# Windowed attention stack: which engine copies the own-key blocks, and where v's first half and the row maxima stand

### What does this kernel compute?

```python
def local_attention(q, k, v):          # each window of 32 queries sees its own and the previous 32 keys
    bk2, bv2 = look(bk), look(bv)      # previous block, own block
    sim = einsum('bhwid,bhwjd->bhwij', bq, bk2) * 8.0
    attn = softmax(where(mask, -max, sim), -1)
    return einsum('bhwij,bhwjd->bhwid', attn, bv2)

def attn_layer(x, Wqkv, qs, ksc, Wo):
    q, k, v = split(x @ Wqkv, 3)
    q, k = l2norm(q) * qs, l2norm(k) * ksc     # then the rotary tables on both
    return local_attention(q, k, v) @ Wo

def ffn_layer(x, g, bln, W1, b1, W2, b2):
    a, gate = split((layernorm(x) * g + bln) @ W1 + b1, 2)
    return a * gelu(gate) @ W2 + b2

for i in range(6):
    x = attn_layer(shift_tokens(x), ...) + x
    x = ffn_layer(shift_tokens(x), ...) + x
```

### What was edited?

On TensorE, `project_v(m, 0)` goes from ahead of the turn of k of slot m-1 to behind the projection of k of slot m. On ScalarE, `v_copy(m, 0)` goes from ahead of `turned_out(m - 1, 1)` to behind the squares of k, and the copy of window 2 is left out. `COPIED` is the number of own-key blocks that ScalarE copies: with 2, SyncE's loop `range(COPIED, P // W)` moves windows 2 and 3. On VectorE, `maxima(m - 1)` goes behind `normalise(m, 1)`, and so also behind `gate_bias`, where there is one.

```diff
--- before.py
+++ after.py
@@ -497,7 +497,7 @@
 
         band_moved = [sem(f"band_moved{par}") for par in range(2)]
 
-        COPIED = 3
+        COPIED = 2
         MOVED = 16 * (2 * (P // W) - 1 - COPIED)
         v_prev_moved = [sem(f"v_prev_moved{par}") for par in range(2)]
         diag_moved = [sem(f"diag_moved{par}") for par in range(2)]
@@ -712,14 +712,13 @@
                         project_qk(m, 0)
                     if tail:
                         attn_out(m - 3)
-                    if head:
-                        project_v(m, 0)
                     if scores:
                         turn(m - 1, 1)
                     if tail:
                         centred(m - 3)
                     if head:
                         project_qk(m, 1)
+                        project_v(m, 0)
                     if tail:
                         variance(m - 3)
                     if scores:
@@ -827,7 +826,6 @@
                     if head:
                         squares(m, 0)
                         norms(m, 0)
-                        v_copy(m, 0)
                     if live(m - 1):
                         turned_out(m - 1, 1)
                     if tail:
@@ -836,10 +834,9 @@
                         own_bands(m - 2, (0, 1))
                     if head:
                         squares(m, 1)
+                        v_copy(m, 0)
                     if tail:
                         rstds(m - 3)
-                    if live(m - 2):
-                        own_bands(m - 2, (2,))
                     if head:
                         norms(m, 1)
                     if tail:
@@ -975,12 +972,12 @@
                         sum_squares(m, 1)
                     if tail:
                         scale_centred(m - 3)
-                    if live(m - 1):
-                        maxima(m - 1)
                     if tail and (m - 3) % TILES == 0:
                         gate_bias(m - 3)
                     if head:
                         normalise(m, 1)
+                    if live(m - 1):
+                        maxima(m - 1)
                     if tail and (m - 3) % TILES == 0:
                         up_bias(m - 3)
                     if tail:

```

### What did one profiled run look like?

How to read it: one execution, slowest core, us unless ns; L and a number is a source line. 1 busy time by engine, 2 the same in 40 slices (tenths; PEclk the granted TensorE clock), 3 DMA queues, 4 the chain that set the end, 5 groups by cost and what they waited for, 6 DMA issues and landing times. The chain is left out here.

```text
span 580.8 us, 15612 instructions; the slowest of 8 cores (571.1 to 580.8 us)
## 1 busy us (share of the span) xinstructions
PE 500.1 (86%) x6194; PEld 352.5 (61%) x6218; DVE 433.3 (75%) x669; ACT 412.2 (71%) x777; POOL 374.4 (64%) x265
## 2 busy tenths in 40 slices
PE   4686799999999999999999999999996764688875
PEld 3433466777677776767677776667665653444453
DVE  3656788889888888888888887878885227467843
ACT  3244678898888889888888988778985442366663
POOL 3058887877877797787778777768772105266440
PEclk9889899999999999999999999999999685556678
DMA  5910000421125212242015311220111104000000
GB/s 136 299 68 2 24 24 19 112 62 29 31 63 152 46 26 70 50 136 58 22 52 127 91 28 28 62 60 21 29 34 27 27 4 142 1 1 2 1 1 9
DMA packets 31610, 31.62 MB, mean 54 GB/s; under 512 B 15793, under 2 KB 24498, under 8 KB 30770
## 3 DMA queue, kind: packets, MB, share of 16 engines
q1 hardware_dynamic: 31538, 30.62, 19.9%
HBM read 20.64 MB, written 0.13 MB: 36 GB/s over the span
## 5 line engine op out<-in xcount | busy, mean ns | idle before, releaser
L1019 POOL TENSOR_TENSOR wa_qks<-wa_qkn,wa_tab_s 128x512 f32<-128x512 f32 x96 | 148.2, 1565 | 51.7 <-DVE wa_qkn L877 51.7
L1025 POOL TENSOR_TENSOR wa_qkc<-wa_qkc,wa_qks 128x1024 f32<-128x1024 f32 x48 | 113.0, 2355 | 34.9 <-DVE wa_qkc L886 31.0
L871 DVE TENSOR_REDUCE wa_ssq<-wa_sq 128x16 f32<-128x1024 f32 x48 | 58.6, 1220 | 46.2 <-ACT wa_sq L759 46.2
L886 DVE TENSOR_TENSOR wa_qkc<-wa_qkn,wa_tab_c 128x1024 f32<-128x1024 f32 x48 | 61.8, 1288 | 1.5
L652 PE MATMUL wa_ps_vo<-st_band,wa_v_sb 128*64 128x128 f32 x768 | 54.3, 284 | 8.4 <-ACT wa_v_sb L767 7.6
L670 PEld LDWEIGHTS wa_ps_t<-wa_o_sb,st_o 128*128 128x128 f32 x384 | 48.0, 197 | 13.0 <-issue 10.0
L1029 POOL TENSOR_TENSOR wa_prob<-wa_prob,wa_srec 128x1024 f32<-128x1024 f32 x24 | 45.7, 1904 | 13.3 <-DVE wa_srec L906 13.3
L652 PEld LDWEIGHTS wa_ps_vo<-st_band,wa_v_sb 128*64 128x64 f32 x768 | 43.1, 140 | 16.8 <-issue 16.4
L595 PE MATMUL wa_ps_q<-st_qkv,XS 128*128 128x512 f32 x96 | 49.9, 645 | 3.8 <-ACT wa_qT L776 2.2
L606 PE MATMUL wa_ps_vo<-st_qkv,XS 128*128 128x512 f32 x96 | 52.5, 629 | 0.5 <-ACT wa_v_sb L767 0.5
L670 PE MATMUL wa_ps_t<-wa_o_sb,st_o 128*128 128x128 f32 x384 | 48.6, 281 | 2.1 <-ACT wa_o_sb L795 2.1
(11 more groups left out here) (209 smaller groups left out, 1110.6 us busy)
## 6 DMA issues: line engine op xcount, KB each, us to landing
st_qkv<-in_w_qkv SPq DMA_DIRECT2D x6, 1024.0 KB, 8.1
st_band<-wa_probT SPq DMA_DIRECT2D x96, 64.0 KB, 2.0
st_qkv<-in_w_qkv SPq DMA_DIRECT2D x6, 512.0 KB, 4.7
st_o<-in_w_o SPq DMA_DIRECT2D x6, 512.0 KB, 5.0
st_up<-in_w_up SPq DMA_DIRECT2D x6, 384.0 KB, 7.1
wa_v_prev<-wa_v_sb SPq DMA_DIRECT2D x72, 32.0 KB, 1.9
st_down<-in_w_down SPq DMA_DIRECT2D x6, 192.0 KB, 7.2
st_diag<-wa_probT SPq DMA_DIRECT2D x72, 16.0 KB, 2.3
```

Of the source, the lines that this page charges most:

```text
L871: dve.tensor_reduce(ssq[:, x, :], sq[:, x], AX.X, ALU.add).then_inc(ssq_done, 1)
L886: dve.tensor_tensor(qkc[:, x], qkn[:, x], table, ALU.mult).then_inc(cosined, 1)
L1019: last = pool.tensor_tensor(qks[:, x, :, to], qkn[:, x, :, src], table, ALU.mult)
L1025: pool.tensor_tensor(qkc[:, x], qkc[:, x], qks[:, x], ALU.add).then_inc(rotated, 1)
```

### How long did it take before?

| what | value |
|---|---|
| time, median of 3 runs | 581.71 us |
| the profiled execution: its own time, its span on the slowest core | 582.62 us, 580.8 us |
| spans of the 8 cores | 571.1 to 580.8 us |
| mean granted TensorE clock of the slowest core | 0.915 of full speed |
| TensorE matmul busy | 500.1 us (86%), 6194 instructions |
| VectorE busy | 433.3 us (75%), 669 instructions |
| ScalarE busy | 412.2 us (71%), 777 instructions |
| GpSimd busy | 374.4 us (64%), 265 instructions |
| own-key copies by ScalarE | 72, mean 623 ns each |

### What was expected?

The prediction took VectorE's and TensorE's fixed orders, meeting at the hidden product, to bound the 16.9 us period. It summed 581.7 - 2.5 (ordinary periods) + 6 (bias-column periods) to about 585 us, range 577 to 592.

### Faster or slower?

The edit cost 2.4% of the run time.

The changed kernel takes 596.31 us (median of 4 runs, 591.97 to 599.68), against 581.71 us for the kernel before in the same comparison; the ratio is 1.0245, 95% interval 1.0200 to 1.0289. Now and then an execution of either kernel is slower at a lower granted clock, and all times and ratios here leave these executions out. The change made the kernel slower by about 14 us, where 585 us had been forecast. The profiled execution took 597.87 us, with a span of 595.8 us on its slowest core.

What follows compares the result with a forecast made beforehand.

Steps and rivals of the forecast that it cites:

- VectorE and TensorE are almost without gaps, and the period ends by their fixed orders at the hidden product: Steady part: a 16.9 us period ends by both engines' fixed orders, which meet at the hidden product, not by one slow operation.
- The gap of 0.40 us ahead of the squares' sum of k closes, and 0.15 us is left of it per period: VectorE, periods without bias columns: k's work begins about 0.6 us earlier; 0.15 us gained each, 2.5 us over 15 to 18.
- The diagonal transfers come 0.6 us later, about as late as TensorE can take them: SyncE: the extra own-key transfer delays its four diagonal transfers 0.6 us, about TensorE's limit; no loss entered in the sum.
- The periods with bias columns lose 1.0 us each, 6 us together: VectorE, 6 periods: the 1.23 us maxima, moved behind bias and k's normalising, put the hidden product back about 1.0 us each.
- v's first half only changes places: TensorE: projecting v's first half later only reorders work; one reason given why little of the closed gap arrives.

### Why was the prediction wrong?

The change made the kernel 2.45% slower, 596.3 us, where 585 us was forecast. Two things carry the loss. The first, which the forecast priced at nothing, is the own-key transfer moved to SyncE: it puts the four transfers of the diagonal block, for which a product of TensorE has to wait, 0.6 us later, while ScalarE's shorter order and v's new place bring TensorE there 0.4 us earlier. TensorE's idle time for them rose from 2.6 to 12.2 us (mean of the cores; 16.6 us on the slowest). The second is the place of the row maxima behind the bias columns. v's move alone costs a further 0.7%. With one own-key block not moved at all, so that SyncE issued as many transfers as before, the changed kernel took 590.0 us; with the row maxima also back at their old place 579.2 us, below the kernel before (ratio 0.9962).

A row of the kernel before, from an ordinary period, bears on the first point below (start us, duration us, engine, work, idle before it and its releaser):

```profile
300.78 1.22 DVE L871 TENSOR_REDUCE wa_ssq<-wa_sq 128x16 f32<-128x1024 f32 x1 [1.26 <-ACT wa_sq L759]
```

Point by point:

- **VectorE and TensorE are almost without gaps, and the period ends by their fixed orders at the hidden product.** Held in part. VectorE stands idle 1.26 us per period (median), ahead of the squares' sum of q, which waits behind TensorE's projection of q. So what delays TensorE ahead of that projection delays VectorE too. On TensorE a third thing ended the period, the landing of the diagonal transfers, whose product stands between the band's products and the down projection.
- **The gap of 0.40 us ahead of the squares' sum of k closes, and 0.15 us is left of it per period.** It closed. The gain is there only where the diagonal transfers come in time: with one own block not moved, the median periods without bias columns fell from 16.97 and 16.91 us to 16.71 and 16.74 us, 0.2 us each, 2.3 us together. The forecast of 2.5 us was of the right size. In the kernel as changed it doesn't arrive: those with diagonal transfers have a median of 17.18 us, and the others 16.87 us.
- **The diagonal transfers come 0.6 us later, about as late as TensorE can take them.** This step failed. The delay was right, but its price was put at nothing. Three things were left out. First, TensorE comes earlier by the same change. Counted from the start of VectorE's `flip`, which releases SyncE, the last diagonal transfer landed at 8.50 us and its product began at 9.05 us before the change (medians), so 0.55 us were to spare. After it the transfer landed at 9.10 us, but the band's product, which begins 0.90 us ahead of the diagonal one, began at 7.78 us instead of 8.15 us, so TensorE could have gone on at 8.68 us. Second, the landing times scatter, and the forecast took the slack from one quiet period: the kernel before already waited there 5 times, 4.3 us in all and up to 2.1 us, from 100 to 470 us of its trace. In the changed kernel most of the waits in ordinary periods are 0.2 to 1.3 us and some 1.8 to 3.3 us, and the 11 ordinary periods with diagonal transfers grew by 5.0 us in the mean of the cores instead of shrinking by 1.7 us. Third, beside seven of the long waits TensorE's granted clock fell to half, which it never did in these periods before the change, and all seven were on three cores. The slowest core is the metric: 390.5 us for the 22 measured periods against 382.1 us in the mean. With window 2's copy given back to ScalarE it was 380.8 us at most and 380.0 us in the mean.
- **The periods with bias columns lose 1.0 us each, 6 us together.** Held: 5.6 us in the mean of the cores, of which 4.6 us went when the maxima alone were put back (107.4 to 102.8 us). The row maxima used to fill the wait for the gate's projection (0.36 us left); now VectorE idles 1.36 us there and does the maxima afterwards. With the copy back on ScalarE, the maxima's place cost more: 592.0 us, against 585.2 us when they too were put back.
- **v's first half only changes places.** Nearly. v's move alone took 585.2 us, ratio 1.0072 (1.0043 to 1.0100), though the 22 measured periods grew by only 1.5 us in all; they begin 1.9 us later. It also makes the late transfers dearer. With only the own-key transfer moved to SyncE the kernel took 586.9 us, with 5.1 us of idle time for the diagonal; with v moved as well it took 594.2 us, with 11.7 us. The transfers landed equally late in both (9.07 and 9.10 us behind the start of `flip`), but the band's product began at 8.03 us in the first and at 7.76 us in the second. v's move alone, with three copies on ScalarE, left it at 8.18 us, so it takes both the shorter ScalarE order and v's move to bring TensorE there early.

The costs do not add up simply, and none of them has one price. Taken out of the changed kernel, the own-key transfer is worth 4 us where ScalarE does the copy instead (592.0 us) and 6 us where nobody does (590.0 us), and added to the kernel before 5 us (586.9 us). The maxima's place is worth 2 us where the transfers stay late (596.3 to 594.2 us, which isn't clear of the scatter; 4.9 us in the mean of the cores), and 7 to 11 us where they are in time (592.0 to 585.2 us; 590.0 to 579.2 us). With both put back, v's move alone left, 11 of the 14 us are gone (585.2 us). What stays open is how v's move alone costs 0.7%, and why single transfers land up to 4.8 us behind their issue.

Two sentences of the Trainium skill bear on this. In "DMA: Bandwidth & Descriptors", "Anatomy of one DMA — SWDGE (gpsimd) path", a transfer that GpSimd issues has a fixed cost of about 2 us whatever its size; the transfers here are issued by SyncE, and the trace has about the same for them, 2.3 us median for 16 KB of the diagonal and 2.0 us for 64 KB of the band. In the same page, "Issuing engines are not separate DMA queues", the time to initiate a transfer is called usually small relative to the transfer itself. Here it was 0.6 us at the issuing engine against 2.3 us to land, and because nine transfers are issued one behind another, it is the issue time that decides when the last one starts.

### What carries over to other kernels?

A copy taken off a busy engine and given to the DMA queue costs its issue time to every transfer issued behind it: find who waits for those, ask whether the same change brings the waiting engine there earlier, and take the slack from all periods of the trace and its tail, not from one. A small existing wait on a transfer (here 4.3 us, five times) says that its slack is already gone for part of the time. Read the granted clock beside every long wait of TensorE: here it fell to half beside seven of the ten longest, which then cost more than their length. Before an operation is moved behind a wait, look at whether it was what filled that wait: here the row maxima of 1.2 us did, in six periods.

### What did the runs show of the hardware?

- In the changed kernel SyncE issued own-key transfers at 0.59 us each and diagonal ones (16 KB) at 0.61 us (medians), with single ones up to 2.4 us, and the diagonal ones landed 1.8 to 4.8 us behind the issue.
- Late landings are irregular: the same kernel gave 9.8 to 16.6 us of idle time for the diagonal on its eight cores in one execution, and spans from 577.8 to 595.8 us.
- Behind a wait of 3.31 us TensorE's granted clock was at half (0.52 over 3.5 us), and 8 matmuls of 128x128 took 1.89 us there instead of 1.04 us. Of the ten waits of 1.9 us and more for the diagonal in periods 3 to 23, seven had such a fall beside them.
